# Three GNN layers on one core: half of the prologue's counts on ScalarE, clears from SyncE, 24 row gathers in flight, and two units at the head of each layer round taken by one-hot products

## The chip, the cores and the metric

The kernel runs on one core of one Trainium2 chip. Its time is the device time of one execution in microseconds; the number before is the median of three runs. The profiled execution is a separate one, with its own time.

## What is computed

200,000 edges, sorted by destination, link 6,250 nodes of 64 features. Three message layers run first, on `h = relu(layernorm(x))`, then one softmax aggregation with a two-layer network. Cut to what matters:

```
for l in range(3):
    m_in = concatenate([x[dst], x[src], edge_attr])        # 200000 x 144
    m = relu(m_in @ msg_w[l] + msg_b[l])
    agg = segment_sum(m, dst)                              # 6250 x 64
    x = relu(concatenate([x, agg]) @ upd_w[l] + upd_b[l])
...
msg = relu(x[src]) + EPS
w = softmax of msg * t over the edges of each dst
out = segment_sum(msg * w, dst) + x;  relu(out @ W1 + b1) @ W2 + b2
```

## The kernel before

The edge list is padded and cut into two halves that run side by side on the two halves of the partitions, and each half into 196 **units** of 512 edges. A unit needs three summands per edge: the destination's row (constant over a run of edges, so the row is put in `start_rows` only where a node's run starts, loaded into `V`, turned on TensorE into `psV` and filled along the run by a scan on VectorE, L1287), the edge attributes (`At`, a product with `wc` into `psB`, L1000 and L1005) and the source's row. VectorE adds them (L1297), ScalarE takes the relu (L768), VectorE sums along the runs by a second scan (L1304), TensorE turns the sums (`turn_sums`, L976), ScalarE copies and stores them (`store`).

The source's row comes in one of two ways. A **fetched** unit takes eight indirect DMAs of GpSimd (`fetch`, L649) from `table` into one of ten slots of `G`, and TensorE turns them into `psB` (L1009). A **dense** (picked) unit takes no gather: for each of the 49 blocks of nodes a one-hot tile `oh` (128 x 1026) is made, 43 of 49 on VectorE (`hot`, L1255) and 6 on ScalarE (L752, L756, a pair for each), and TensorE multiplies it with three bf16 `pieces` of the table (`pick`, L967, 6 matmuls a block). `oh` has 14 slots.

A **lap** is six units, five fetched and one dense, whose 49 picks are spread over the six. A layer round is 16 turns of two laps, and after them `TAIL` = 4 fetched units. Each engine has its own stream in this order. SyncE's stream (`load_unit`) loads `At` and `V` unit by unit; at the last unit of each lap it first waits for the lap's last gather and loads the indices of the lap after next (`load_layer_idx`), so that `At` of that last unit, which TensorE uses together with that of the unit before it, is loaded after that wait.

Between two rounds lies the **seam**: GpSimd gathers the sums of all nodes (49 DMAs, L687), the update and the new table are computed group by group, GpSimd scatters the rows of `start_rows` (49 DMAs, L659), gets one seam row, and starts to fetch.

The **prologue**: SyncE loads the inputs and stores the `keep` mask; VectorE counts for each of the 49 columns of nodes how many rows of 256 edges end before it (L1158, 49 passes over 784 values), then comes the layer norm, then 49 gathered rows of `dst` are counted (L634 on GpSimd, L1203 on VectorE, a ring of four) with the table's groups (L1192) between them. `upto` and `before` go through DRAM, from them come `start_i` and `end_i`, and GpSimd scatters. ScalarE issues the 32 clears of `start_rows` meanwhile (L740, three in flight, each 1617 KB). GpSimd waits for all clears (`all_cleared`) before its first scatter.

Of the kernel before, what the change touches and what calls it, by code (L numbers as in the profile page):

```python
# [21 lines left out]
P = 128  # L22
N = 6250
D = 64
# [17 lines left out]
TAIL = 4  # L42
UNITS = TURN * TURNS
assert LAYER_TURN * LAYER_TURNS + TAIL == UNITS
# [13 lines left out]
FIRST_COPY = 16  # L58
assert FIRST_COPY + NG <= CLEARS and 3 * NG <= NT
# [72 lines left out]

def layer_steps(x):

    return range(sum(LAYER_PICKS[:x]), sum(LAYER_PICKS[:x + 1]))
# [13 lines left out]
LATE_HOTS = LAYERS * LAYER_LAPS * (NT - len(ON_ACT)) + sum(a not in ON_ACT for a in layer_steps(0))  # L149
# [12 lines left out]
def build(nc, x, src, src_rows, layer_src, layer_rows, src_seam, dst, dst_before, dst_last, attr, msg_w, msg_b, upd_w, upd_b, w1, b1, w2, b2, t, out):  # L162
    with ExitStack() as ctx:  # L163
# [57 lines left out]
        row_i = sb("row_i", [P, NT], I32)  # L221
        upto = sb("upto", [P, NT])
# [53 lines left out]

        def message_bank(j):
            return psD if dense(j) else psM[slot(j) % 3]
# [29 lines left out]
        row_got = [sem(f"row_got{i}") for i in range(4)]  # L308
# [38 lines left out]
        dve_turn = sem("dve_turn")  # L347
        idx_ready = [sem(f"idx_ready{q}") for q in range(LAPS)]
# [60 lines left out]
        layer_keep_l = keep_d[:, 0:(LAYER_LAPS + 1) * LAYER_LAP * UE].rearrange("h (l e) -> h l e", e=LAYER_LAP * UE)  # L409
# [26 lines left out]
        def _(sp):  # L436
# [17 lines left out]

            sp.wait_ge(keep_ready, 1)
# [11 lines left out]
            sp.wait_ge(upto_ready, 1)  # L467
            sp.dma_start(bounds_d[1:NP + 1].rearrange("(p c) -> p c", p=P), upto[:, :]).then_inc(bounds_stored, 16)
            sp.wait_ge(bounds_stored, 32)
            sp.dma_start(before[:, :], bounds_d[0:NP].rearrange("(p c) -> p c", p=P)).then_inc(bounds_loaded, 16)  # L470
# [4 lines left out]
            def load_layer_keep(n, q):  # L475
                for h in range(2):
                    sp.dma_start(keep[D * h:D * h + D, q, 0:LAYER_LAP * UE],
                                 layer_keep_l[h, n].partition_broadcast(D)).then_inc(keep_loaded[q], 16)

# [14 lines left out]
            def round_edges(l):  # L494
# [13 lines left out]

                sp.wait_ge(seam_got, l * 16 + 16)
# [3 lines left out]
                def load_unit(u, w, j):  # L513

                    x = j % LAYER_LAP
                    sp.wait_ge(b_ready, freed(w, 4 + x % 2))
                    sp.dma_start(At[attr_rows(x), j // 2 % 2, :], attr_u[u]).then_inc(attr_ready[j // 2 % 2], 16)
                    sp.wait_ge(v_turned, freed(w, 2))
                    for h in range(2):
                        sp.dma_start(V[:, j % 2, :, h, :], start_u[h, u]).then_inc(v_ready[j % 2], 16)  # L520

                with sp.Fori(0, LAYER_TURNS) as i:
                    for j in range(LAYER_TURN):
                        w, q, x = l * UNITS + i * LAYER_TURN + j, j // LAYER_LAP, j % LAYER_LAP
                        if x == 2:
                            sp.wait_ge(away_ready, (l * LAYER_TURNS + i) * LAPS + (q + 1))
                            sp.sem_inc(sp_turn, 1)
                            load_layer_near(i * LAPS + (q + 1))
# [9 lines left out]
                        load_unit(i * LAYER_TURN + j, w, j)  # L538
                for j in range(TAIL):
                    load_unit(UNITS - TAIL + j, l * UNITS + (UNITS - TAIL + j), j)  # L540
                if not isinstance(l, int):
                    sp.wait_ge(gathered[TAIL - 1], l * (layer_fetches(TAIL - 1) * 128) + layer_fetches(TAIL - 1) * 128)
                    load_layer_idx(0, 0)
                    sp.wait_ge(s_ready, l * UNITS + (UNITS + CREDIT))
                    load_layer_keep(0, 0)
# [7 lines left out]
            load_layer_near(0)  # L553
            load_layer_keep(0, 0)
# [11 lines left out]
            sp.wait_ge(away_ready, LAYERS * LAYER_LAPS + 1)  # L566
# [14 lines left out]
            def turn(i, last=False):  # L581
                for q in range(LAPS - 1 if last else LAPS):
# [3 lines left out]
                    sp.wait_ge(away_ready, i * LAPS + (LAYERS * LAYER_LAPS + q + 2))  # L586
# [33 lines left out]
        def _(pool):  # L620
# [10 lines left out]
            for c in range(NT):  # L631
                if c >= 4:
                    pool.wait_ge(row_counted, c - 3)
                pool.indirect_dma_start(  # L634
                    out=G[:, c % 4].rearrange("p k h f -> p (k h f)")[:, 0:ROW].bitcast(I32), out_offset=None, in_=dst_rows,
                    in_offset=bass.IndirectOffsetOnAxis(ap=row_i[:, c:c + 1], axis=0)).then_inc(row_got[c % 4], 16)
# [17 lines left out]
            def round_edges(l):  # L654
# [15 lines left out]
                def layer_fetch(i, j):  # L670
                    q = j // LAYER_LAP
                    fetch(l * UNITS + i * LAYER_TURN + j, LAYER_TURN, (l * (LAYER_TURNS + 1 - q) + i) * 16 + 16, q,
# [41 lines left out]
        def _(act):  # L714
            act.wait_ge(zero_ready, 1)
            act.wait_ge(last_loaded, 16)
            act.wait_ge(dst_loaded, 32)
            act.wait_ge(x_loaded, 16)
            zeros = So[:, :, :].rearrange("p r f -> p (r f)")[:, 0:ZW].unsqueeze(1)
# [17 lines left out]
            for q in range(CLEARS):  # L737
                if q >= 3:
                    act.wait_ge(*clear_marks[q - 3])
                act.dma_start(clear_v[:, 2 * q:2 * q + 2, :], zeros.broadcast_to([P, 2, ZW])).then_inc(clear_marks[q][0], 16)  # L740
                if q == FIRST_COPY - 1:
                    act.wait_ge(var_ready, 1)
                    nc.scalar.activation(std[:, :], var[:, :], ACT.Sqrt).then_inc(std_ready, 1)
                if FIRST_COPY <= q < FIRST_COPY + NG:
                    columns(tab_turned, tab_copied, psN, table_columns, 0, q - FIRST_COPY, tab_mult)

# [12 lines left out]
            def hots(t, q, x):  # L759
                for a in layer_steps(x):  # L760
                    if a in ON_ACT:
                        hot(t * LAPS + q, q, a)

            def round_edges(l):
# [15 lines left out]

                with act.Fori(0, LAYER_TURNS) as i:
                    for j in range(LAYER_TURN):
                        u = i * LAYER_TURN + j
                        message(l * UNITS + u, j)
                        ti, tj = layer_after(l * LAYER_TURNS + i, j)
                        hots(ti, tj // LAYER_LAP, tj % LAYER_LAP)
                        if j > 0:
                            store(i * LAYER_TURN + (j - 1), l * UNITS + i * LAYER_TURN + (j - 1), j - 1)
                    store(i * LAYER_TURN + (LAYER_TURN - 1), l * UNITS + i * LAYER_TURN + (LAYER_TURN - 1), LAYER_TURN - 1)
# [50 lines left out]
            def front(i, j):  # L840

                v, r, q, x = i * TURN + j, j % 2, j // LAP, j % LAP
                if dense(j):
                    act.wait_ge(oh_used, i * (LAPS * NT) + ((LAYERS * LAYER_LAPS + q + 1) * NT + CREDIT))
# [4 lines left out]
                if x == 0:  # L849
                    act.wait_ge(keep_loaded[q], i * 32 + (LAYERS * (LAYER_TURNS + 1 - q) * 32 + 32))  # L850
# [59 lines left out]
        def _(pe):  # L910
# [50 lines left out]
            def pick(q, a, made, count):  # L961
# [3 lines left out]
                for s in range(PIECES):  # L965
                    for h in range(2):
                        ins = pe.matmul(psD[D * h:D * h + D, :], pieces[:, a, s, :], oh[:, n, h, 0:UE],  # L967
                                        start=(a == 0 and s == 0), stop=False, skip_group_check=True)
# [10 lines left out]
            def round_edges(l):  # L979
# [5 lines left out]
                def turn_unit(w, j, fetches):  # L985

                    r, x = j % 2, j % LAYER_LAP
                    e = j // 2 % 2
                    pe.wait_ge(v_ready[r], (w - j) * 16 + 32 * (j // 2) + 32)
                    pe.wait_ge(filled, freed(w, 2))  # L990
                    for k in range(K):
                        ins = pe.transpose(by_k(psV[r][:, :], k), V[:, r, k].rearrange("p h f -> p (h f)"), ident[:, :])  # L992
                        if layer_dense(j) and k == 0:
                            ins.then_inc(b_ready, 1)
                    ins.then_inc(v_turned, 1)

                    if x % 2 == 0:
                        pe.wait_ge(attr_ready[e], (w - j) * 8 + 32 * (j // 4) + 32)
# [547 lines left out]
```

## Time and profile before

| | us |
|---|---|
| median of three runs | 7436.58 (7435.89 to 7437.96) |
| the profiled execution | 7433.14 |
| its span | 7430.7 |
| busy: TensorE / VectorE / GpSimd / ScalarE | 6140.4 / 6256.4 / 5456.8 / 2832.5 |
| GpSimd in `fetch` (L649), 5280 DMAs | 5040.4 busy, 1632.4 idle before them |

The span is that of the engines' instructions; the profiled execution's own time is 2.4 us more. Busy time counts no register, branch, semaphore and DMA-issuing instructions. An engine's idle time stands with the instruction that it came before, and with what released it; "issue" means that nothing which the profile shows was waited for.

### The profile page before, as it was taken

The numbers are of one execution on the slowest core, as the hardware profiler recorded it, in microseconds if no ns is written. First come the engines' busy times: TensorE is split into PE (matmuls) and PEld (weight loads), VectorE is DVE, ScalarE is ACT, GpSimd is POOL, SyncE is SP. The second block draws the span as 40 slices with busy tenths as digits, with TensorE's granted clock in tenths as the row PEclk, the third lists the DMA queues.
The fourth block names the chain that finished last, engine by engine and source line by source line (L and its number), as shares of the span: only waits on it lengthen the run. The fifth ranks groups of instructions, "written<-read, shape, count | busy, mean of one in ns | idle before, by whom it ended". The sixth has DMA issues, their size and how long they took to land. (4 is left out here: it accounts for less than half of the span.)

```text
span 7430.7 us, 152436 instructions
## 1 busy us (share of the span) xinstructions
PE 6140.4 (83%) x47395; PEld 3438.7 (46%) x47395; DVE 6256.4 (84%) x9206; ACT 2832.5 (38%) x4082; POOL 5456.8 (73%) x5684
## 2 busy tenths in 40 slices
PE   2599999999489999999759999999966777787777
PEld 2255555555245555555435555555533444444444
DVE  6599999999379999999739999999977888888886
ACT  0133333333133433333313333333424555555553
POOL 2777777777777777777777777777767777777774
PEclk9999999999699999999869999999977888888886
DMA  8344444444244444444424444444433444444442
GB/s 351 80 115 118 115 116 117 119 114 113 54 112 114 117 116 119 111 116 118 99 62 116 117 118 112 115 119 114 117 74 109 132 131 131 132 131 131 131 131 87
DMA packets 1183330, 881.64 MB, mean 119 GB/s; under 512 B 804243, under 2 KB 956502, under 8 KB 1182998
## 3 DMA queue, kind: packets, MB, share of 16 engines
q1 hardware_dynamic: 738022, 325.45, 16.9%
q0 software_dynamic: 182384, 192.74, 14.2%
q10 hardware_dynamic: 262720, 361.38, 13.5%
q14 instruction: 156, 1.28, 0.1%
q8 instruction: 48, 0.79, 0.0%
HBM read 504.60 MB, written 374.35 MB: 118 GB/s over the span
## 5 line engine op out<-in xcount | busy, mean ns | idle before, releaser
L649 POOL DMA_INDIRECT G<-table,idx x5280 | 5040.4, 955 | 1632.4 <-issue 1628.7
L967 PE MATMUL psN<-oh,pieces 128*64 128x512 bf16 x36456 | 4216.9, 389 | 1.8 <-DVE big L1430 1.8
L1255 DVE TENSOR_SCALAR oh<-away 128x1026 bf16<-128x1026 int16 (+1 forms) x5507 | 3070.6, 620 | 105.7 <-PE psN L967 32.6
L967 PEld LDWEIGHTS psN<-oh,pieces 128*64 128x64 bf16 x36456 | 2063.8, 112 | 1919.0 <-issue 187.1
L768 ACT ACTIVATE psN<-pre 128x512 f32<-128x512 f32 x588 | 353.9, 602 | 3055.8 <-DVE pre L1297 2936.7
L1287 DVE TENSOR_TENSOR_SCAN afill<-keep,afill,psV 128x512 f32<-128x512 uint8 x588 | 747.7, 1272 | 199.2 <-PE psV L992 195.4
L1304 DVE TENSOR_TENSOR_SCAN sT<-keep,sT,psN 128x512 f32<-128x512 uint8 x588 | 747.2, 1271 | 42.2 <-ACT psN L768 40.9
L752 ACT ACTIVATE apart<-away,lane_minus 128x1026 bf16<-128x1026 int16 x577 | 654.8, 1135 | 40.0 <-DVE away L1247 40.0
L756 ACT ACTIVATE oh<-apart 128x1026 bf16<-128x1026 bf16 x577 | 612.6, 1062 | 129.6 <-PE psN L967 71.5
L992 PE MATMUL psV<-ident,V 128*128 128x128 f32 x2352 | 389.4, 289 | 246.0 <-DMA V<-start_rows 246.0
L1000 PE MATMUL psB<-At,wc 32*128 32x512 f32 x588 | 371.6, 715 | 241.6 <-DMA At<-attr 240.7
L976 PE MATMUL psS<-ident,sT 128*128 128x128 f32 x2364 | 417.7, 303 | 118.1 <-DVE sT L1304 118.1
L1297 DVE TENSOR_TENSOR pre<-afill,psB 128x512 f32<-128x512 f32 x492 | 337.9, 687 | 203.6 <-PE psB L1009 187.2
L992 PEld LDWEIGHTS psV<-ident,V 128*128 128x128 f32 x2352 | 250.2, 142 | 484.3 <-issue 484.3
L976 PEld LDWEIGHTS psS<-ident,sT 128*128 128x128 f32 x2364 | 348.7, 209 | 142.5 <-DVE sT L1304 80.5
L1009 PEld LDWEIGHTS psB<-ident,G 128*128 128x128 f32 x1968 | 232.0, 149 | 295.8 <-issue 249.6
L775 ACT ACTIVATE So<-psS 128x512 f32<-128x512 f32 x588 | 341.1, 580 | 68.6 <-issue 61.1
L1009 PE MATMUL psB<-ident,G 128*128 128x128 f32 x1968 | 337.3, 298 | 35.8 <-DMA G<-table,idx 35.8
L1418 DVE TENSOR_TENSOR_SCAN big<-psV,big,pre 128x512 f32<-128x512 f32 x196 | 251.7, 1284 | 25.6 <-ACT pre L852 15.8
L863 ACT ACTIVATE big<-big 128x512 f32<-128x512 f32 x196 | 123.7, 631 | 367.7 <-issue 190.9
L877 ACT ACTIVATE So<-psS 128x512 f32<-128x512 f32 x196 | 116.2, 593 | 384.1 <-PE psV L1082 384.0
L1432 DVE TENSOR_TENSOR_SCAN afill<-psS,afill,big 128x512 f32<-128x512 f32 x196 | 249.5, 1273 | 0.0
(150 smaller groups left out, 4070.1 us busy)
## 6 DMA issues: line engine op xcount, KB each, us to landing
V<-start_rows SPq DMA_DIRECT2D x1176, 128.0 KB
sums<-So ACTq DMA_DIRECT2D x1176, 128.0 KB
numden<-So ACTq DMA_DIRECT2D x392, 256.0 KB
G<-table,idx POOLq DMA_INDIRECT x5280
start_rows<-So ACTq DMA_DIRECT2D x32, 1617.0 KB, 12.2
maxima<-big ACTq DMA_DIRECT2D x196, 256.0 KB
near<-layer_rows SPq DMA_DIRECT2D x97, 513.0 KB
keep<-keep_d SPq DMA_DIRECT2D x198, 192.0 KB
```

What stands on the lines that cost most here:

```text
L649: pool.indirect_dma_start(out=G[:, g, k, h, :], out_offset=None, in_=table, in_offset=bass.IndirectOffsetOnAxis(ap=idx[:, q, c + 2 * k + h ...
L752: nc.scalar.activation(apart[:, :, 0:NEAR // 3], away_rows(q, False), ACT.Abs, bias=lane_minus[:, a:a + 1]).then_inc(apart_ready, 1)
L756: nc.scalar.activation(hot_rows(oh_at(q, a), False), apart[:, :, 0:NEAR // 3], ACT.Relu, bias=1.0, scale=-1.0).then_inc(oh_act, 1)
L768: nc.scalar.activation(psK[:, :], pre[:, j % 2, :], ACT.Relu).then_inc(m_ready, 1)
L967: ins = pe.matmul(psD[D * h:D * h + D, :], pieces[:, a, s, :], oh[:, n, h, 0:UE], start=(a == 0 and s == 0), stop=False, skip_group_check= ...
L976: ins = pe.transpose(psS[r][:, k * P:(k + 1) * P], by_k(sT[:, r, :], k), ident[:, :])
L992: ins = pe.transpose(by_k(psV[r][:, :], k), V[:, r, k].rearrange("p h f -> p (h f)"), ident[:, :])
L1000: pe.matmul(psB[r][:, :], wc[attr_rows(x), :], At[attr_rows(x), e, :], start=True, stop=False)
L1009: ins = pe.matmul(by_k(psB[r][:, :], k), G[:, layer_slot(j), k].rearrange("p h f -> p (h f)"), ident[:, :], start=False, stop=(k == K - 1) ...
L1255: ts(hot_rows(oh_at(q, a), late), away_rows(q, late), float(a), None, ALU.is_equal).then_inc(oh_ready, 1)
L1287: nc.vector.tensor_tensor_scan(afill[:, r, :], kept, psV[r][:, :], afill[:, 1 - r, UE - 1:UE], ALU.mult, ALU.add).then_inc(filled, 1)
L1304: nc.vector.tensor_tensor_scan(sT[:, r, :], kept, psK[:, :], sT[:, 1 - r, UE - 1:UE], ALU.mult, ALU.add).then_inc(s_ready, 1)
```

## The change

The prologue: ScalarE counts the last 24 of the 49 columns by the sum of a sign (VectorE turns this sum into the count), VectorE the first 25. The clears move from ScalarE's stream to SyncE's: three before the stores of the mask, 29 after them. The ring of gathered rows has 24 places instead of four. The stores and loads of the bounds move from SyncE to ScalarE.

The layer round: `HEAD` = 2 units at its start are picked, with no fetch, their products going into `psB[0]` and `psB[1]`; `TAIL` goes from 4 to 2. SyncE loads the two units' attributes and the next two `near` rows before it waits for the seam row. Each layer makes one-hot tiles for 34 laps instead of 32, and fetches 162 units instead of 164. The order of attribute slots is turned by one pair, and the head's mask has a load of its own.

```diff
-TAIL = 4
+HEAD = 2
+TAIL = 2
+HOT_LAPS = HEAD + LAYER_LAPS
+EARLY_CLEARS = 3
+DVE_ROWS = 25
+ROW_SLOTS = 24
 # SyncE, prologue
+            sp.wait_ge(zero_ready, 1)
+            for q in range(EARLY_CLEARS):
+                clear(q)
             sp.wait_ge(keep_ready, 1)
...
             sp.dma_start(bounds_d[0:1].rearrange("(a b) -> a b", a=1), zero_col[:, :]).then_inc(bounds_stored, 16)
-            sp.wait_ge(upto_ready, 1)
...
+            for q in range(EARLY_CLEARS, CLEARS):
+                clear(q)
 # SyncE, layer round
+                for j in range(HEAD):
+                    load_attr(j, l * UNITS + j, j, 0)
+                for n in range(1, HEAD + 1):
+                    sp.wait_ge(away_ready, l * HOT_LAPS + n)
+                    load_layer_near(n)
                 sp.wait_ge(seam_got, l * 16 + 16)
...
+                for j in range(HEAD):
+                    load_starts(j, l * UNITS + j, j)
 # GpSimd
             for c in range(NT):
-                if c >= 4:
-                    pool.wait_ge(row_counted, c - 3)
+                if c >= ROW_SLOTS:
+                    pool.wait_ge(row_counted, c - ROW_SLOTS + 1)
 # ScalarE, prologue
+            act.wait_ge(last_loaded, 16)
+            act.wait_ge(nodes_ready, 1)
+            for c in range(DVE_ROWS, NT):
+                act.wait_ge(rows_counted, c - DVE_ROWS)
+                nc.scalar.activation(row_wide(afill), row_wide(pre).bitcast(I32), ACT.Sign, scale=-1.0, bias=node_half[:, c:c + 1],
+                                     accum_out=row_f[:, c:c + 1]).then_inc(rows_counted, 1)
...
+            act.wait_ge(upto_ready, 1)
+            act.dma_start(bounds_d[1:NP + 1].rearrange("(p c) -> p c", p=P), upto[:, :]).then_inc(bounds_stored, 16)
 # ScalarE, layer round
+                for x in range(1, LAYER_LAP):
+                    hots(l * HOT_LAPS, 0, x)
+                for x in range(LAYER_LAP):
+                    hots(l * HOT_LAPS + 1, 1, x)
+                hots(l * HOT_LAPS + HEAD, 0, 0)
+                for j in range(HEAD):
+                    message(l * UNITS + j, j)
+                    store(j, l * UNITS + j, j)
 # TensorE, layer round
+                pe.wait_ge(attr_ready[0], l * (8 * UNITS) + 32)
+                pe.wait_ge(pre_ready, freed(l * UNITS, 1))
+                attr_pair(0, 0, psB)
+                for r in range(HEAD):
+                    for a in range(NT):
+                        layer_pick(l * HOT_LAPS + r, r, a, psB[r])
+                for r in range(HEAD):
+                    w = l * UNITS + r
+                    turn_starts(w, r, True)
+                    turn_sums(w - 1, 1 - r)
+                pe.wait_ge(pre_ready, done(l * UNITS + (HEAD - 1)))
 # VectorE, prologue
-            for c in range(NT):
+            for c in range(DVE_ROWS):
...
+            dve.wait_ge(rows_counted, NT - DVE_ROWS)
+            step(nc.vector.tensor_scalar(row_f[:, DVE_ROWS:NT], row_f[:, DVE_ROWS:NT], 0.5, ROWS / 2, ALU.mult, ALU.add))
 # VectorE, layer round
+                first = l * HOT_LAPS
+                spread(first + 1, 1)
+                layer_hots(first, 0, range(LAYER_PICKS[0], NT))
+                layer_hots(first + 1, 1, layer_steps(0))
+                dve.wait_ge(oh_ready, hots_made(first + 1, 0))
+                spread(first + HEAD, 0)
+                layer_hots(first + 1, 1, range(LAYER_PICKS[0], NT))
+                layer_hots(first + HEAD, 0, layer_steps(0))
+                for r in range(HEAD):
+                    w, kept = l * UNITS + r, keep[:, 1, r * UE:(r + 1) * UE]
+                    fill(w, r, kept)
+                    add(w, r, psB[r], first + r)
+                    total(w, r, kept)
```

## Rows read from the trace of the kernel before

**Rows 1.** Page, costliest groups: form, count | busy us, mean ns | idle before, releaser.
```profile
L649 POOL DMA_INDIRECT G<-table,idx x5280 | 5040.4, 955 | 1632.4 <-issue 1628.7
L1255 DVE TENSOR_SCALAR oh<-away 128x1026 bf16<-128x1026 int16 (+1 forms) x5507 | 3070.6, 620 | 105.7 <-PE psN L967 32.6
L752 ACT ACTIVATE apart<-away,lane_minus 128x1026 bf16<-128x1026 int16 x577 | 654.8, 1135 | 40.0 <-DVE away L1247 40.0
```
**Rows 2.** Timeline of TensorE in layer 1: start, us, instruction [idle before, releaser].
```profile
2314.73 0.69 PE L1000 MATMUL psB<-At,wc 32*128 32x512 f32 x1
...
2361.27 0.69 PE L1000 MATMUL psB<-At,wc 32*128 32x512 f32 x1
...
2397.19 1.22 PE L1000 MATMUL psB<-At,wc 32*128 32x512 f32 x1 [4.94 <-DMA At<-attr]
```
**Rows 3.** Windows: stretch, busy PE, PEld, DVE, ACT, POOL (count), granted clock, DMA share, GB/s.
```profile
2100.00:2500.00 400.00, 370.69 (x2993) 204.05 (x2992) 365.81 (x496) 154.76 (x192) 302.42 (x321) 0.97 0.47 116
...
6000.00:6400.00 400.00, 312.11 (x2458) 181.72 (x2454) 349.82 (x595) 203.93 (x365) 305.23 (x312) 0.88 0.45 132
```
**Rows 4.** Timeline of GpSimd at the seam from layer 0 to layer 1.
```profile
1904.62 0.94 POOL L687 DMA_INDIRECT nodes<-sums,end_i  x1 [11.92 <-DMA sums<-So]
...
2042.60 0.96 POOL L649 DMA_INDIRECT G<-table,idx  x1 [0.30 <-issue]
```
**Rows 5.** Timeline of VectorE at that seam.
```profile
1884.27 1.28 DVE L1304 TENSOR_TENSOR_SCAN sT<-keep,sT,psN 128x512 f32<-128x512 uint8 x1 [0.83 <-ACT psN L768]
...
1897.91 1.28 DVE L1304 TENSOR_TENSOR_SCAN sT<-keep,sT,psN 128x512 f32<-128x512 uint8 x1 [0.77 <-ACT psN L768]
...
2052.49 1.28 DVE L1287 TENSOR_TENSOR_SCAN afill<-keep,afill,psV 128x512 f32<-128x512 uint8 x1 [59.28 <-PE psV L992]
```
**Rows 6.** Timeline of TensorE behind that seam, the picks of one fetched unit.
```profile
2066.21 5.38 PE L967 MATMUL psN<-oh,pieces 128*64 128x512 bf16 x48
```
**Rows 7.** Timeline of VectorE in the prologue.
```profile
11.38 1.02 DVE L1158 SCALAR_TENSOR_TENSOR m<-pre,node_f,sT 128x784 f32<-128x784 int32 x1
...
98.96 0.48 DVE L1203 SCALAR_TENSOR_TENSOR m<-G,node_f,sT 128x256 f32<-128x256 int32 x1 [3.04 <-DMA G<-dst,row_i]
...
99.99 0.48 DVE L1203 SCALAR_TENSOR_TENSOR m<-G,node_f,sT 128x256 f32<-128x256 int32 x1 [0.53 <-DMA G<-dst,row_i]
...
172.90 0.21 DVE L1210 SCALAR_TENSOR_TENSOR upto<-row_f,upto 128x49 f32<-128x49 f32 x1
...
178.13 0.19 DVE L1224 CAST start_i<-tmp 128x49 int32<-128x49 f32 x1
```
**Rows 8.** Timeline of GpSimd in the prologue.
```profile
64.97 1.30 POOL L634 DMA_INDIRECT G<-dst,row_i  x1 [53.55 <-DVE row_i L1163]
...
85.66 0.94 POOL L634 DMA_INDIRECT G<-dst,row_i  x1 [13.08 <-DVE m L1203]
...
169.61 0.95 POOL L634 DMA_INDIRECT G<-dst,row_i  x1 [0.30 <-issue]
...
181.72 1.20 POOL L659 DMA_INDIRECT start_rows<-big,start_i  x1 [1.47 <-issue]
```
**Rows 9.** Source line L634: ns min/median/max, first and last start; time to landing.
```profile
L634 POOL DMA_INDIRECT G<-dst,row_i x49: 940/946/3503, 65.0 to 169.6; - x49
...
DMA to landing us min/median/max: 2.7/7.4/9.7
```
**Rows 10.** Source line L740, the clears, the same columns.
```profile
L740 ACTq DMA_DIRECT2D start_rows<-So x32: 378/378/1367, 13.9 to 146.8; - x32
...
DMA to landing us min/median/max: 6.9/12.2/15.0
```
**Rows 11.** Windows of the prologue, columns as in rows 3.
```profile
50.00:60.00 10.00, 0.00 (x0) 0.00 (x0) 9.64 (x21) 0.00 (x0) 0.00 (x0) 1.00 1.02 411
```
**Rows 12.** Timeline of SyncE in the prologue.
```profile
9.16 1.16 SPq L457 DMA_DIRECT2D keep_d<-big  x2
...
23.25 0.31 SPq L466 DMA_DIRECT2D bounds_d<-zero_col  x1
```

More of the change, by code:

```diff
@@ L57 @@
 CLEARS = 32
-FIRST_COPY = 16
-assert FIRST_COPY + NG <= CLEARS and 3 * NG <= NT
+EARLY_CLEARS = 3
+DVE_ROWS = 25
+ROW_SLOTS = 24
+assert 3 * NG <= NT
 EPS_LN = 1e-5
@@ L146, in hots_made @@
     return lap * len(mine) + (mine.index(a) + 1)
-LATE_HOTS = LAYERS * LAYER_LAPS * (NT - len(ON_ACT)) + sum(a not in ON_ACT for a in layer_steps(0))
+LATE_HOTS = LAYERS * HOT_LAPS * (NT - len(ON_ACT)) + sum(a not in ON_ACT for a in layer_steps(0))
 def oh_at(q, a):
@@ L307, in build @@
         rows_found = sem("rows_found")
-        row_got = [sem(f"row_got{i}") for i in range(4)]
+        row_got = [sem(f"row_got{i}") for i in range(ROW_SLOTS)]
+        nodes_ready = sem("nodes_ready")
+        rows_counted = sem("rows_counted")
         row_counted = sem("row_counted")
@@ L478, in load_layer_keep, with load_head_keep @@
                                  layer_keep_l[h, n].partition_broadcast(D)).then_inc(keep_loaded[q], 16)
+            def load_head_keep():
+                for h in range(2):
+                    sp.dma_start(keep[D * h:D * h + D, 1, 0:HEAD * UE],
+                                 keep_d[h, 0:HEAD * UE].partition_broadcast(D)).then_inc(keep_loaded[1], 16)
             def load_layer_near(n):
@@ L553, in _ @@
             load_layer_near(0)
+            load_head_keep()
             load_layer_keep(0, 0)
@@ L966, in pick @@
                     for h in range(2):
-                        ins = pe.matmul(psD[D * h:D * h + D, :], pieces[:, a, s, :], oh[:, n, h, 0:UE],
-                                        start=(a == 0 and s == 0), stop=False, skip_group_check=True)
+                        ins = pe.matmul(bank[D * h:D * h + D, :], pieces[:, a, s, :], oh[:, n, h, 0:UE],
+                                        start=(bank is psD and a == 0 and s == 0), stop=False, skip_group_check=True)
                 ins.then_inc(oh_used, 1)
@@ L1321, in round_edges @@
                             layer_hots(lap, nq, steps[:4])
-                            add(w, j, t * LAPS + q)
+                            add(w, r, psD, this)
                             layer_hots(lap, nq, steps[4:6])
@@ L1326, in round_edges @@
                         else:
-                            add(w, j, None)
+                            add(w, r, psB[r])
                             layer_hots(lap, nq, steps[:3])
@@ L1337, in round_edges @@
                     fill(w, j, kept)
-                    add(w, j, None)
+                    add(w, j, psB[j])
                     total(w, j, kept)
```

200 lines of the change are left out of this document (107 added, 93 removed).

## The prediction

> **What bounds the kernel now.** I read the costliest groups first. GpSimd's fetches are 5280 DMAs with 5040.4 us busy and 1632.4 us idle ahead of them, of which 1628.7 is "issue" [rows 1]: it waits for nobody, and 6672.8 / 5280 = 1.26 us is its pace, 1.25 inside a layer. A fetched unit is 8 of them, 10.0 us; a lap has five, 49.9 us. TensorE is busier by share but has room: from the attribute product of one lap's first unit to that of the next it took 46.5 us where hardly anything stopped it, 2314.73 to 2361.27 [rows 2]. In the lap behind it TensorE stands 4.94 us at `At` of the lap's fifth and sixth unit. That load lies in SyncE's stream behind the wait for the lap's last gather, so this idle time is GpSimd's pace seen from TensorE. Busy shares of 93% for TensorE and 91% for VectorE at a granted clock of 0.97 [rows 3] do not speak against it: they are of one lap's 49.9 us, and 3.4 us of slack remain.
>
> So each layer goes by GpSimd: 164 units, 1640 us, and then the seam. In the seam GpSimd is again on the path: its last gather's unit is summed at 1897.91 and the gathers of sums start at 1904.62 after 11.92 us idle [rows 4, 5]; from there 49 gathers and 49 scatters run back to back, and fetching starts at 2042.60. VectorE sits idle for 59.28 us in it, TensorE as well [rows 5].
>
> The prologue's chain is: counts on VectorE from 11.38 to 64.97, layer norm, gathered rows counted until 172.90, indices at 178.13, first scatter at 181.72 [rows 7, 8].
>
> **The change, the layers.** Two units of each layer lose their fetches: GpSimd's stream gets 2 x 10.0 = 20.0 us shorter. What ends last then? The last fetch of the seam shown ended at 1904.62 - 11.92 = 1892.7, and without two units ends at 1872.7. TensorE and VectorE were not waiting for the tail's first two units: in the trace VectorE sums the second of them from 1884.27 and the fourth from 1897.91 [rows 5]. After the change the second is the last. Its own chain (picks of the last lap, then two units) doesn't get shorter, so the seam starts 1897.91 - 1884.27 = 13.6 us earlier and not 20. That is the term per seam; the lower bound is 10, if the tail's chain also loses its warm start, the upper bound the 20.0. Three seams: 40.9 us.
>
> What is added must be hidden. The head is 98 picks. At 5.38 us for eight [rows 6] they take TensorE 66 us. VectorE makes 86 of the 98 tiles at 0.62 us, 53 us, and ScalarE 12 at twice 1.14, 27 us [rows 1], both below TensorE. The cover is the scatter. The pieces are ready at 2052.49 - 59.28 = 1993.2 (the end of VectorE's last work before its idle time, rows 5), attributes and the next `near` rows some 6 us later because SyncE issues them behind the table's stores; from 2000 the picks run to 2066, with a slow start of the clock to about 2070. Before, TensorE took the first unit's starts at 2051. So the picks outlast their cover by about 19 us, and the two units then go through fill, add, relu and sum one after the other. Two such units took 13.6 us in the tail with a wait for a gather in them; without it I take 9. The loop starts at about 2079 instead of 2051. This lateness isn't paid: GpSimd starts to fetch at 2042.60 as before, and its ten slots hold 100 us of its work. TensorE's own lap ends at 2079 + 46.5 = 2126, some 12 us behind GpSimd's pace, and it gains 3.4 us in each lap: four laps of 32. A price appears only if the lateness is over 32 x 3.4 = 109 us. SyncE's next indices, loaded at the first lap's end, are needed at 2042.6 + 100 = 2143 and issued by 2110. Queued on VectorE behind the new wait for `near` are the tiles of 90 blocks; TensorE has eight tiles (5.4 us) in hand when it starts, so up to 5 us are hidden there, and above that it is lateness again.
>
> **The change, the prologue.** VectorE's counts: 25 x 1.09 = 27 us, the pace from (64.97 - 11.38) / 49 [rows 7, 8]. ScalarE's 24: one over 1026 values takes 1.14 us [rows 1], so over 784 I take 0.9 and 0.2 for the accumulator and the wait on itself, 26 us; bounds 22 and 36. Row numbers are ready at 40 instead of 65, and the layer norm ends at 61 instead of 85.
>
> The gathers: with four places the ring moved at (169.61 - 85.66) / 44 = 1.91 us, each landing after 7.4 us at the median [rows 8, 9]. Two issued together landed 1.03 us apart (counts at 98.96 and 99.99, rows 7): it was the latency that bound. With 24 places they are issued at GpSimd's 1.25 us. GpSimd is held while VectorE does some of the layer norm: the longest of the 49 took 3.50 us instead of 0.94 [rows 9]. I take 9 issued by 61, so the 49th at 61 + 50 = 111 and landed at 118. The table's 13 groups ran beside the counts before, and I take them to end with them again; 20 us more would still lie within the slack below. `upto` is at 120. Its way through DRAM took 3.5 of the 5.2 us from 172.90 to 178.13 with free DMA engines; under the clears two trips of up to 7.4 make it 15: the indices come at 137, and with the seam's parts 141.
>
> Were that all, the scatter would start 41 us earlier. But GpSimd also waits for all clears, and before they had slack: issued from 13.9 to 146.8, the last landed at 146.8 + 12.2 = 159 [rows 10]. A clear of 1617 KB at 411 GB/s [rows 11] is 4.03 us. 32 of them are 129, and 41 gathers of 128 KB at 0.32 are 13; that makes 142 of the 145 us seen, so the DMA engines are full and the clears can't be pressed. After: SyncE starts at 9, the first three land behind the loads at 13 + 12 = 25. Then come the stores of the mask and of its pad, one waiting for the other. Before, the two trips took from 9.16 to 23.25 [rows 12] under other traffic; now the DMA engines are otherwise empty, and I take 6 us, with 3 and 14 as bounds. Clears go on at 31.5, with bytes at 33. 29 x 4.03 = 117 and 49 gathers x 0.32 = 16 end at 166. The first scatter starts at 166 instead of 181.7: **15.7 us**, and not 41. What is late next is the index chain, 25 us below. Bounds of the term: 6 and 41.
>
> The stretch from first scatter to first fetch is unchanged. The mask's load of its own, two `near` loads a layer and the extra stores are SyncE's and ScalarE's issues in their idle stretches, at nothing; if that cover goes, each is 0.5 us of lateness in the sense above.
>
> **Sum:** 15.7 + 40.9 = 56.6 us. From the profiled 7433.1 that gives 7376.5. The median of the runs stands 3.4 us above the profiled execution, so I predict 7380 for the median.
>
> **A rule against the ring.** The two counts 1.03 us apart speak for a gather pace that the clears leave free. The Trainium skill, "DMA: Bandwidth & Descriptors", Queues, rings and completion order, says that a DMA engine takes turns between its queues by whole packets. By that rule 24 gathers in flight get one turn in two beside the clears, so that more in flight need not bring more. It depends on how long a turn of the clears is, and this trace has only short pairs for it. Its result is rival 2.
>
> **Rivals.**
> 1. The clears don't bind. If the gathers and the clears overlap better than bytes at one rate, or the gap at the mask is 3 us, the end of the clears moves towards 155 or the index chain's 141. For it: 145 us held a stall of some us. Against: the windows show a DMA share of 1.02 with 411 GB/s. Time: 7380 - 11 to - 25, 7355 to 7369.
> 2. The gathers share with the clears. At 2.3 us each, the slower side of the 1.91 seen, they land from 48 to 48 + 48 x 2.3 = 158, the indices stand at 179, the scatter starts at 179: gain 3 us, time 7393. It decides from (166 - 21 - 48) / 48 = 2.0 us on. The total pace of 1.91 is near; the 1.03 speaks against.
> 3. The tail's chain takes no part: all of 20 us per seam, 7380 - 19 = 7361. VectorE's row at 1884.27 speaks against.
> 4. TensorE becomes the bound and the kernel gets slower. The place is the lap: 46.5 us at a granted clock of 0.97 becomes 49.9 at 0.90, and beyond that each lap of the 96 pays. To eat the 57 us takes 0.6 us a lap, a clock of 0.89; at the 0.88 of the last round [rows 3] the lap would be 51.3 and the loss 96 x 1.3 = 127, less 57: 7507. For it: such clocks exist here, and TensorE gets 1764 more products. Against: they lie in the seams, where it stood still, and layers 0 to 2 show 0.97 throughout.
> 5. The change doesn't do what it says: the head stays off its cover because attributes or `near` come late, and lateness plus slack use up the gain of the seams; only the prologue remains, about 7421.
>
> **How the numbers follow.** Forecast 0.62 (own range 7364 to 7396), rival 1 0.12, rival 2 0.12, rival 3 0.05, rival 4 0.04, rival 5 0.05. The range 7352 to 7404 takes in rivals 1 to 3 and leaves out 4 and 5. About 0.2% (15 us) is what a measurement of this kernel can tell from no change. Faster: 0.91, with nearly all of the first four cases and rival 5's larger half; same 0.05; slower 0.04.
>
> **What would show it.** Right: first scatter at 160 to 172 with its wait ended by a clear; upto near 120; `fetch` still without waits; the attribute wait gone for some four laps of each layer and then back at 2.5 us a lap on average; the wait before the gathers of sums about 18 us instead of 11.92. Wrong: a first scatter released by VectorE's indices; GpSimd waiting for TensorE's slots early in a layer; a granted clock in the laps under 0.90.

## The result, and the profile after

The changed kernel takes 7387.27 us (median of four runs, 7380.14 to 7391.65) against 7436.24 before (median of four as well, 7432.49 to 7437.96): ratio 0.9933, interval 0.9921 to 0.9944, 49 us faster. 7380 was forecast, a gain of 57. The profiled execution took 7388.43 us with a span of 7386.4.

The page of the changed kernel, its costliest groups, columns as in [rows 1]:

```profile
L700 POOL DMA_INDIRECT G<-table,idx x5232 | 4997.5, 955 | 1617.8 <-issue 1611.1
L1337 DVE TENSOR_SCALAR oh<-away 128x1026 bf16<-128x1026 int16 (+1 forms) x5765 | 3234.5, 623 | 124.8 <-PE psN L1026 35.4
L1057 PE MATMUL psB<-At,wc 32*128 32x512 f32 x984 | 366.7, 684 | 327.7 <-DMA At<-attr 246.2
```

GpSimd still waits for nobody inside the layers: 48 fetches fewer, the same 955 ns, and 1611.1 of the 1617.8 us idle are "issue". TensorE's wait for `At` is 246.2 us in all (240.7 before), 32.6 of them ahead of the heads of layers 1 and 2. In the laps it is back by a layer's end, so TensorE has caught up with GpSimd by then. It comes back at once in layer 0, behind six laps in layer 1 and behind two in layer 2, where four were forecast. The granted clock over the laps is 0.97 in each of the three layers. (That 984 products stand in one line is a matter of the program's text: two lines of the kernel before have become one.)

The share of each stretch shows in GpSimd's timeline at the points where it goes on to another job; of the changed kernel:

```profile
39.54 1.30 POOL L685 DMA_INDIRECT G<-dst,row_i  x1 [28.28 <-DVE row_i L1245]
...
136.78 0.43 POOL L689 PARTITION_ALL_REDUCE seam_all<-seam_part  x1 [25.40 <-DVEq L1316]
...
170.13 1.20 POOL L710 DMA_INDIRECT start_rows<-big,start_i  x1 [32.91 <-issue]
...
244.12 0.95 POOL L700 DMA_INDIRECT G<-table,idx  x1 [0.30 <-issue]
...
1881.26 0.94 POOL L738 DMA_INDIRECT nodes<-sums,end_i  x1 [19.42 <-DMA sums<-So]
...
2021.80 0.96 POOL L700 DMA_INDIRECT G<-table,idx  x1 [0.30 <-issue]
...
3658.57 0.94 POOL L738 DMA_INDIRECT nodes<-sums,end_i  x1 [19.02 <-DMA sums<-So]
...
5432.13 0.94 POOL L738 DMA_INDIRECT nodes<-sums,end_i  x1 [17.07 <-DMA sums<-So]
```

Against the kernel before, whose first scatter is in [rows 8] and whose first seam in [rows 4] (its two later seams started at 3692.28 and 5479.50 and its first fetch came at 255.07):

| point | before | after | ahead | gained in the stretch |
|---|---|---|---|---|
| first scatter | 181.72 | 170.13 | 11.6 | 11.6 |
| first fetch | 255.07 | 244.12 | 11.0 | -0.6 |
| sums of layer 0 | 1904.62 | 1881.26 | 23.4 | 12.4 |
| first fetch of layer 1 | 2042.60 | 2021.80 | 20.8 | -2.6 |
| sums of layer 1 | 3692.28 | 3658.57 | 33.7 | 12.9 |
| first fetch of layer 2 | 3830.43 | 3797.25 | 33.2 | -0.5 |
| sums of layer 2 | 5479.50 | 5432.13 | 47.4 | 14.2 |
| last gathers | 7349.23 | 7305.58 | 43.7 | -3.7 |

The first scatter waits 32.91 us behind the last index work, and the profile writes "issue" there. The releaser has to be read elsewhere. The source line of the clears, of the changed kernel:

```profile
L482 SPq DMA_DIRECT2D start_rows<-So x32: 372/372/1927, 7.5 to 155.8; - x32
its engine sat idle before it (us, times) until:
who waited for it (us, times):
  POOL start_rows L710: 32.9, 1
```

And its windows about the mask's stores and the end of the clears, columns as in [rows 3]; the DMA share is the last column but one:

```profile
20.00:25.00 5.00, 0.00 (x0) 0.00 (x0) 4.86 (x9) 4.84 (x11) 0.00 (x0) 1.00 1.02 418
25.00:30.00 5.00, 0.00 (x0) 0.00 (x0) 4.82 (x11) 4.84 (x11) 0.00 (x0) 1.00 0.31 121
30.00:35.00 5.00, 0.00 (x0) 0.00 (x0) 4.85 (x10) 4.87 (x9) 0.00 (x0) 1.00 0.35 135
35.00:40.00 5.00, 0.00 (x0) 0.00 (x0) 4.46 (x11) 4.67 (x9) 0.46 (x1) 1.00 1.02 415
```

Some 7 us of full traffic are missing between 25 and 35 us, while SyncE waits for the mask and its pad. Apart from that the engines are full from 15 to 165 us. The clears themselves end later than they did: the last is issued at 155.8 and was issued at 146.8 before [rows 10].

The head, TensorE's timeline of the changed kernel at the seam from layer 0 to layer 1 ([rows 5, 6] stood there before):

```profile
1981.86 2.08 PE L1057 MATMUL psB<-At,wc 32*128 32x512 f32 x4 [18.41 <-DMA At<-attr]
1983.87 65.71 PE L1026 MATMUL psB<-oh,pieces 128*64 128x512 bf16 x588
2049.51 0.66 PE L1049 MATMUL psV<-ident,V 128*128 128x128 f32 x4
...
2057.28 1.11 PE L1049 MATMUL psV<-ident,V 128*128 128x128 f32 x4 [1.99 <-DVE pre L1378]
```

The 588 products run in one piece, 65.71 us for the 66 forecast, in the time of the scatter. The first unit of the loop comes 35.5 us behind the first fetch, where 36.4 was forecast. In layer 0 it is 20.6 us, in layer 2 27.3.

### The profile page after: what moved, and what is told of

It is laid out like the page before. It is cut to its first block and busy times, and to the rows that moved or that the text cites. A ratio compares the mean times of both kernels' runs of the same rounds, so it can differ in the third digit from the quotient of the medians.

```text
span 7386.4 us, 157168 instructions
## 1 busy us (share of the span) xinstructions
PE 6334.9 (86%) x49135; PEld 3554.4 (48%) x49135; DVE 6398.1 (87%) x9424; ACT 2938.5 (40%) x4203; POOL 5423.0 (73%) x5636
## 3 DMA queue, kind: packets, MB, share of 16 engines
q10 hardware_dynamic: 254304, 308.44, 11.9%
## 5 line engine op out<-in xcount | busy, mean ns | idle before, releaser
L700 POOL DMA_INDIRECT G<-table,idx x5232 | 4997.5, 955 | 1617.8 <-issue 1611.1
L1337 DVE TENSOR_SCALAR oh<-away 128x1026 bf16<-128x1026 int16 (+1 forms) x5765 | 3234.5, 623 | 124.8 <-PE psN L1026 35.4
L1384 DVE TENSOR_TENSOR_SCAN sT<-keep,sT,psN 128x512 f32<-128x512 uint8 x588 | 747.4, 1271 | 51.2 <-ACT psN L819 47.4
L807 ACT ACTIVATE oh<-apart 128x1026 bf16<-128x1026 bf16 x613 | 650.8, 1062 | 279.0 <-PE psB L1026 156.2
L803 ACT ACTIVATE apart<-away,lane_minus 128x1026 bf16<-128x1026 int16 x613 | 696.2, 1136 | 73.2 <-DVE away L1329 69.0
L1057 PE MATMUL psB<-At,wc 32*128 32x512 f32 x984 | 366.7, 684 | 327.7 <-DMA At<-attr 246.2
L1035 PE MATMUL psS<-ident,sT 128*128 128x128 f32 x2364 | 414.5, 301 | 133.8 <-DVE sT L1384 133.8
L826 ACT ACTIVATE So<-psS 128x512 f32<-128x512 f32 x588 | 341.2, 580 | 92.3 <-issue 65.0
L1057 PEld LDWEIGHTS psB<-At,wc 32*128 32x128 f32 x984 | 93.7, 192 | 384.3 <-DMA At<-attr 234.5
L1161 PE MATMUL psS<-ident,sT 128*128 128x128 f32 x784 | 157.0, 327 | 141.7 <-DVE sT L1530 117.8
L1513 DVE TENSOR_TENSOR_SCAN big<-psV,big,pre 128x512 f32<-128x512 f32 x196 | 251.7, 1284 | 25.6 <-ACT pre L911 15.7
```

The source lines that it names most:

```text
L700: pool.indirect_dma_start(out=G[:, g, k, h, :], out_offset=None, in_=table, in_offset=bass.IndirectOffsetOnAxis(ap=idx[:, q, c + 2 * k + h ...
L803: nc.scalar.activation(apart[:, :, 0:NEAR // 3], away_rows(q, False), ACT.Abs, bias=lane_minus[:, a:a + 1]).then_inc(apart_ready, 1)
L807: nc.scalar.activation(hot_rows(oh_at(q, a), False), apart[:, :, 0:NEAR // 3], ACT.Relu, bias=1.0, scale=-1.0).then_inc(oh_act, 1)
L1035: ins = pe.transpose(psS[r][:, k * P:(k + 1) * P], by_k(sT[:, r, :], k), ident[:, :])
L1057: pe.matmul(bank[:, :], wc[attr_rows(x + c), :], At[attr_rows(x + c), e, :], start=(bank is not psD), stop=False, skip_group_check=True)
L1337: ts(hot_rows(oh_at(q, a), late), away_rows(q, late), float(a), None, ALU.is_equal).then_inc(oh_ready, 1)
```

## The experiments

The theory after the result: two effects that add, both read at GpSimd. The prologue is worth the 11 us by which the clears end earlier than the indices did, whatever the counts and the ring save; the layers are worth what remains when 20 us of fetches go and TensorE's and VectorE's chain of the last two units takes over the layer's end. The rivals: that one part carries all, that the index chain sets the scatter, that TensorE's lateness has a price.

Where a kernel is compared with the changed one, the changed one's median is 7386.15, from the first experiment. The first four kernels ran on one chip, the next four and the last three on two others. The kernel before, run beside each group, had medians of 7434.8, 7436.1 and 7434.0, so some 2 us of a difference between groups can be the chip's.

**1. The parts.** The changed kernel again, its layer rounds under the prologue of before, and its prologue over the layer rounds of before, on one chip with the kernel before (7434.76).

> The changed kernel as it is, for reference beside the other three. Expected 49 us below the kernel before (7387), within 5 us; first scatter of start_rows at 170 us, the wait ahead of the first gather of sums 17 to 19 us in each of the three seams.

> The layer rounds of the change with the prologue of before. Theory (two effects that add): the layers are worth what the trace shows less the prologue, 49 - 11 = 38 us; first fetch at 255 us as before, each seam 12 to 14 us earlier. The rival, that the head's gain needs the earlier start or that the prologue's gain is lost later, gives 49 or under 30 us.

```diff
 # a_head_only: SyncE's, ScalarE's and VectorE's prologue as before
+DVE_ROWS = NT
+ROW_SLOTS = 4
...
+            for q in range(CLEARS):
+                if q >= 3:
+                    act.wait_ge(*clear_marks[q - 3])
+                act.dma_start(clear_v[:, 2 * q:2 * q + 2, :], ...)
```

> The prologue of the change with the layer rounds of before. Theory: first scatter at 168 to 171 us, first fetch 11 us earlier than before, and the whole kernel 11 us faster (7425), since everything behind goes by GpSimd's own pace. Rival: what starts earlier waits later, 0 us; or the index chain was the bound, 40 us.

```diff
 # a_prologue_only: the kernel before, with
+EARLY_CLEARS = 3
+DVE_ROWS = 25
+ROW_SLOTS = 24
...
```

| kernel | median | lowest to highest | ratio, interval |
|---|---|---|---|
| again | 7386.15 | 7385.48 to 7388.69 | 0.9933, 0.9920 to 0.9947 |
| head only | 7399.02 | 7393.22 to 7400.74 | 0.9948, 0.9935 to 0.9962 |
| prologue only | 7423.90 | 7422.12 to 7425.98 | 0.9984, 0.9975 to 0.9994 |

By the medians the head is worth 35.7 us and the prologue 10.9, together 46.6 of 48.6. The two effects add. Expected were 38 and 11.

The traces show more scatter than these sums. With the head alone the three seams came 12.9, 9.4 and 10.7 us earlier, where 12 to 14 was expected of each; their waits were 19.00, 22.50 and 20.74 us (experiment 5 has what differs). With the prologue alone the first scatter and the first fetch in GpSimd's timeline are:

```profile
167.58 1.20 POOL L676 DMA_INDIRECT start_rows<-big,start_i  x1 [29.16 <-issue]
...
240.88 0.95 POOL L666 DMA_INDIRECT G<-table,idx  x1 [0.31 <-issue]
```

That is 14.2 us ahead of the kernel before at the first fetch, where 11 was expected, and of these 8.5 are left at the last gathers. So it is partly chance that the median's 10.9 meets the 11.

**2. What bounds the first scatter.** Four kernels, each with one edit to the changed one.

> The changed kernel with the waits for the mask's stores and its pad taken out of the way of the clears: clears 3 to 6 go out before SyncE waits for the mask's store, and it waits for the pad behind the last clear. Theory (the clears' bytes bound the first scatter): the DMA engines' gap between 25 and 35 us closes, the first scatter starts 6 to 8 us earlier, at 163, and the kernel is 6 to 8 us faster than the changed one. Rival (the clears don't bind, the index chain or a wait behind it does): no difference.

```diff
-            sp.wait_ge(keep_stored, 32)
-            for h in range(2):
-                sp.dma_start(...).then_inc(keep_padded, 16)
-            sp.wait_ge(keep_padded, 32)
             for q in range(EARLY_CLEARS, CLEARS):
                 clear(q)
+                if q == 2 * EARLY_CLEARS:
+                    sp.wait_ge(keep_stored, 32)
+                    for h in range(2):
+                        sp.dma_start(...).then_inc(keep_padded, 16)
+            sp.wait_ge(keep_padded, 32)
```

7377.17 us (7375.02 to 7386.65), ratio 0.9925, interval 0.9912 to 0.9939: 9.0 us under the changed kernel by the medians. Its windows, and its first scatter in GpSimd's timeline:

```profile
25.00:30.00 5.00, 0.00 (x0) 0.00 (x0) 4.82 (x11) 4.87 (x9) 0.00 (x0) 1.00 1.04 412
30.00:35.00 5.00, 0.00 (x0) 0.00 (x0) 4.86 (x9) 4.84 (x11) 0.00 (x0) 1.00 1.00 410
```

```profile
163.39 1.20 POOL L711 DMA_INDIRECT start_rows<-big,start_i  x1 [28.08 <-issue]
```

The gap is closed and the scatter starts at the expected 163, 5.5 to 6.7 us ahead of the two profiled executions of the changed kernel (168.88 and 170.13). These 5.5 to 6.7 are what the edit is shown to be worth. The 9.0 of the medians is less firm: three of the five runs took 7375 to 7377 us and two 7384.57 and 7386.65, and the waits in the seams differ from one execution to the next (below).

> The changed kernel with 40 clears instead of 32, the last eight over the first eight's rows again. Theory (the clears bind, each 4.03 us): the first scatter starts 32 us later, at 202, and the kernel is 32 us slower than the changed one (7419). Rival (the index chain binds and the clears end in its shadow): within 3 us.

```diff
-CLEARS = 32
+CLEARS = 40
-                sp.dma_start(clear_v[:, 2 * q:2 * q + 2, :], ...
+                sp.dma_start(clear_v[:, 2 * (q % 32):2 * (q % 32) + 2, :], ...
```

7419.66 us, ratio 0.9978, interval 0.9967 to 0.9988: 33.5 us above the changed kernel, for 32 expected. GpSimd's timeline of this kernel:

```profile
201.19 1.20 POOL L710 DMA_INDIRECT start_rows<-big,start_i  x1 [64.18 <-issue]
```

> The changed kernel with all 49 counts on VectorE again. Theory: row numbers 25 us later, indices at 160 instead of 135, still ahead of the clears' end at 170: no difference (under 2 us) to the changed kernel. Rival (halving the counts is what the prologue gains by): all of the 11 us lost or 25 us slower.

```diff
-DVE_ROWS = 25
+DVE_ROWS = NT
-            dve.wait_ge(rows_counted, NT - DVE_ROWS)
-            step(nc.vector.tensor_scalar(row_f[:, DVE_ROWS:NT], ...))
```

7386.82 us (7383.47 to 7394.66), ratio 0.9933, interval 0.9919 to 0.9947. Nothing, as the theory said. The index chain ends 25 us later and is still in front of the clears, by 7.47 us; GpSimd's timeline of this kernel:

```profile
161.78 0.43 POOL L689 PARTITION_ALL_REDUCE seam_all<-seam_part  x1 [24.84 <-DVEq L1314]
169.68 1.20 POOL L710 DMA_INDIRECT start_rows<-big,start_i  x1 [7.47 <-issue]
```

> The changed kernel with four places in the ring of row gathers. Theory: the gathers go at 1.9 us behind the layer norm at 60, the last is counted at about 150, indices at 168, first scatter at 170 to 174: 0 to 4 us slower than the changed kernel. Rival (the ring is what the prologue gains by): 10 us and more.

```diff
-ROW_SLOTS = 24
+ROW_SLOTS = 4
```

7389.47 us (7387.95 to 7398.80), ratio 0.9942, interval 0.9929 to 0.9956: 3.3 us above the changed kernel by the medians (2.0 by the gains over the kernel before), inside the expected 0 to 4. Its trace has the index chain as the bound, a little later than expected; GpSimd's timeline:

```profile
175.36 0.43 POOL L689 PARTITION_ALL_REDUCE seam_all<-seam_part  x1 [22.33 <-DVEq L1316]
177.26 1.20 POOL L710 DMA_INDIRECT start_rows<-big,start_i  x1 [1.47 <-issue]
```

The wait ahead of the scatter is 1.47 us, the same as in [rows 8], and comes from the index work alone. So the ring is the half of the prologue's edit that brought the chain under the clears, and the counts on ScalarE bring nothing as long as the clears last until 170. What would become of the ring's 24 places with the clears out of the way was not tried. Nor was the ring alone with the clears left to ScalarE. Before, they were issued there until 146.8, and with all counts on VectorE the indices stand at 162; by these two numbers such a kernel might scatter earlier than 170 (an estimate, no run shows it).

**3. Whether TensorE's lateness costs.** One kernel with a shorter head, one with a longer.

> The changed kernel, the 98 picks of each head with one of the three bf16 pieces (196 products instead of 588; the output lacks the other two pieces' share there). Theory (lateness of TensorE at the layer's start is not paid, since GpSimd sets the pace): VectorE's tiles then set the head's end, 53 us instead of 66, the loop starts 10 us or more earlier, and the time does not change (under 3 us). Rival (the picks outlast their cover at a price): 10 to 13 us in each layer, 30 to 40 in all.

```diff
-                        layer_pick(l * HOT_LAPS + r, r, a, psB[r])
+                        layer_pick(l * HOT_LAPS + r, r, a, psB[r], range(1))
```

7384.71 us (7380.62 to 7385.82), ratio 0.9930, interval 0.9916 to 0.9943: 1.4 us under the changed kernel by the medians. TensorE's timeline of this kernel, at the seam to layer 1:

```profile
1974.71 2.08 PE L1057 MATMUL psB<-At,wc 32*128 32x512 f32 x4 [18.43 <-DMA At<-attr]
...
2037.41 1.11 PE L1049 MATMUL psV<-ident,V 128*128 128x128 f32 x4 [1.61 <-DVE pre L1378]
```

Its first fetch came at 2020.28, so the loop begins 17.1 us behind it instead of 35.5. In layer 0 it is 16.0 instead of 20.6 and in layer 2 15.1 instead of 27.3. That is 4.6, 18.4 and 12.1 us less lateness, 35 in all, and the time moves by 1 to 3 us, where a lateness that is paid would have moved it by 35. So the lateness is free as far as these runs can tell.

> The changed kernel, each pick of the head with six products instead of three (the pieces twice; the output holds that share twice). The head's picks take TensorE 131 us instead of 66, the loop starts about 101 us behind the first fetch. Theory (lateness is free up to GpSimd's ten slots, 100 us, and up to what the laps' slack of 3.4 us gives back, 109 us): GpSimd waits for slots for the first time, some 5 to 15 us in each layer, the attribute wait returns only at the layer's end, and the kernel is 15 to 50 us slower than the changed one, far under the 3 x 66 = 198 us that are added. Rival (the head is on the path): 198 us slower.

```diff
+                        layer_pick(l * HOT_LAPS + r, r, a, psB[r], [0, 1, 2, 0, 1, 2])
```

7456.77 us (7445.73 to 7459.37), ratio 1.0027, interval 1.0015 to 1.0038, 71 us above the changed kernel. Far under the 198 us of added picks, but above the 15 to 50 expected. GpSimd's waits over the whole run of this kernel (line waited for: us in total, times, longest):

```profile
POOL G L700 <- issue: 1612.7, 5210, 24.6
POOL nodes L738 <- DMA sums<-So: 85.8, 3, 44.0
POOL start_rows L710 <- issue: 76.6, 147, 32.1
POOL big L759 <- DMA numden<-G: 45.4, 1, 45.4
POOL nodes L738 <- issue: 43.6, 143, 0.3
POOL G L700 <- DMA idx<-layer_src: 40.3, 8, 16.8
```

Two prices show. GpSimd waits 40.3 us for `idx`: 38.8 of it are three waits, one at each layer's third lap. SyncE loads that lap's indices only after the starts of units that TensorE turns late, so the indices and not the ten slots are the first limit. And the waits for the sums grow from 55.5 to 85.8 us, nearly all of it in layer 2, where one wait is 44.0: there TensorE didn't catch up in 32 laps, while in layers 0 and 1 its attribute wait came back after some 21 and 22. The loop started 83.4, 93.0 and 90.5 us behind the first fetch in the three layers, where 101 was expected, so the bound of 109 us of free lateness was too wide. The granted clock was 0.96 from 3950 to 4600 us, in layer 2, and 0.99 in the like stretches of layers 0 and 1 (350 to 1000, 2150 to 2800). By an estimate from a lap's 46.5 us, 3% of clock is 1.4 us a lap or some 45 in 32 laps, enough for a wait that is longer by 27. Why the clock was lower is open.

**4. The seam.** In the last layer, which loads no mask for a next one, the wait for the sums was 17.07 us and not 19.42 and 19.02.

> The changed kernel with the four loads of the next layer's mask moved behind the load of the seam's sum on SyncE. Theory (those loads delay the last stores of the sums; in the last layer, which loads no next mask, the wait before the gathers of sums is 17.07 us and not 19.42 and 19.02): the waits of the first two seams fall to about 17 us and the kernel is 4 us faster than the changed one. Rival (the 2 us are something else): no difference in the waits.

```diff
-                    sp.wait_ge(s_ready, l * UNITS + (UNITS + CREDIT))
-                    load_head_keep()
-                    load_layer_keep(0, 0)
                 for r in range(2):
                     sp.wait_ge(s_stored[r], ...)
                 sp.dma_start(seam_sum[:, :], ...)
+                if not isinstance(l, int):
+                    sp.wait_ge(s_ready, l * UNITS + (UNITS + CREDIT))
+                    load_head_keep()
+                    load_layer_keep(0, 0)
```

7382.64 us (7380.57 to 7386.74), ratio 0.9932, interval 0.9919 to 0.9946: 3.5 us under the changed kernel by the medians (2.8 by the gains over the kernel before), for 4 expected. The runs overlap: the changed kernel's nine reach from 7380.14 to 7391.65. So the time agrees with the theory and does not show it; the waits do. The waits of its first two seams are 17.45 and 17.69 us; the one of the second in GpSimd's timeline:

```profile
3651.08 0.94 POOL L738 DMA_INDIRECT nodes<-sums,end_i  x1 [17.69 <-DMA sums<-So]
```

> The changed kernel with the pad's wait behind the clears and the mask's loads behind the seam: 9 us of the first, measured, and 4 us of the second, expected: 7373.

7373.14 us (7370.34 to 7380.74), ratio 0.9920, interval 0.9906 to 0.9933. This is the fastest of the kernels run, 13 us under the changed one and 61 under the one before. That it meets the expected 7373 so closely is chance, as its runs spread over 10 us and its three waits for the sums were 19.60, 17.50 and 20.28.

**5. Why the seams differ.** The third seam of `c_keep_behind_seam` waited 20.24 us although no edit touched it. The changed kernel run again had 23.11 us in its second seam; TensorE's timeline of that run ahead of it:

```profile
3610.82 5.38 PE L1026 MATMUL psN<-oh,pieces 128*64 128x512 bf16 x48
3616.13 0.66 PE L1049 MATMUL psV<-ident,V 128*128 128x128 f32 x4
3620.97 1.05 PE L1057 MATMUL psB<-At,wc 32*128 32x512 f32 x1 [4.19 <-DMA At<-attr]
...
3624.72 6.98 PE L1026 MATMUL psN<-oh,pieces 128*64 128x512 bf16 x48
3631.63 0.66 PE L1049 MATMUL psV<-ident,V 128*128 128x128 f32 x4
3632.12 0.64 PE L1035 MATMUL psS<-ident,sT 128*128 128x128 f32 x4
3632.70 6.02 PE L1026 MATMUL psN<-oh,pieces 128*64 128x512 bf16 x54
```

TensorE caught up with GpSimd, stood 4.19 us, and did the next eight picks in 6.98 us instead of 5.38. Its granted clock was 1.00 (2.4 GHz) from 3610 to 3620, 0.60 from 3620 to 3626, 0.75 from 3624 to 3632, both a mixture of 1.2 and 2.4 GHz, and 1.00 again from 3632 to 3640. It does so in some laps and not in others [rows 2]. Where it falls into a layer's last lap, the two last units come that much later. I read the attribute wait of the last lap and the wait for the sums in 30 seams of ten traces (nine kernels). In seams with the mask's loads, waits for `At` of 0.5 to 2.0 us went with waits for the sums of 19.0 to 19.6 us (11 seams), and waits of 4.1 to 4.3 with 22.5 to 23.4 (5 seams). In seams without them it was 16.9 to 18.0 us (7 seams, `At` under 1.6) against 18.5 to 20.7 (7 seams, `At` 2.3 to 4.4). This is a count over traces; no kernel was run that moves the phase by itself.

## Why the prediction was right, and where it was off

- **GpSimd's pace bounds the layers, and the fetches of two units are 20.0 us.** As forecast: between the first fetch and the last GpSimd took 1637.6 us before and 1617.7 after in layer 0. Experiment 3 shows it from the other side.
- **The last two units' chain gives back part: 13.6 us a seam.** 12.4, 12.9 and 14.2 were measured, 39.5 for 40.9, so rival 3 with its 20 fell. The wait ahead of the sums was to be "about 18 us" and is 19.42, 19.02 and 17.07. What the step left out is in experiments 4 and 5: two us of mask loads beside the last stores, and a phase of 3 to 4 us. That GpSimd's last gathers had hidden the phase before is my reading; the three waits of the one trace of the kernel before were alike, 11.92, 11.99 and 11.48.
- **The head is hidden, at a lateness that costs nothing.** The step held, with picks of 65.71 us and a loop start at 35.5 for 36.4 us. That these two are so close is partly chance. The picks were to start 42.6 us ahead of the first fetch and take 70 with the slow start of the clock; they started 37.9 ahead and took 65.7, slow start (0.67 from 1984 to 1990) and all. Its outer bounds did not hold: the first limit is the index load and not the slots, and 90.5 us of lateness were not given back in layer 2. Rival 4 fell with the clock of 0.97 in the laps. (Its own sum is slightly off: 46.5 us at 0.97 become 50.1 at 0.90, not 49.9.)
- **The prologue: row numbers at 40, `upto` at 120, indices with the seam at 141.** Measured 39.5, 118.7 and 137.2, the last gather issued at 110.4 for 111. The ring ran at GpSimd's own pace beside full clears, so rival 2 fell: turns between the queues, which is what the prediction took from the Trainium skill, "DMA: Bandwidth & Descriptors", Queues, rings and completion order, were no limit for the gathers here. How long a turn of the clears is, no run here shows.
- **The clears bind: first scatter at 166.** The mechanism held (experiment 2, four kernels), so rival 1 fell; the size was 4 us too good: 170.13 in this execution and 168.88 in the next. SyncE reached the fourth clear at 32.5 for 31.5, and the last clear, issued at 155.8, landed about 14 us later for 12, with SyncE's loads of indices, `near` and mask issued right behind it. The term was 15.7 and measured 11.0 to the first fetch. With the prologue alone, where the pad's wait ended 2 us sooner and the fourth clear went out at 30.2, it was 14.2 to the first fetch and 10.9 by the medians.
- **What no step had:** 3.7 us between the last seam and the last gathers and 3.1 in two seams. From the late round's first fetch to the last one of its gathers the changed kernel shows 1845.6 us, the kernel before 1841.7, and the eleven experiments' traces 1841.6 to 1845.3. So the 3.7 are within what executions of the same code differ by, and their cause is open. Of the 3.1, 1.6 are a longer wait for the last scatter to land in the first seam (3.58 us for 2.03); in the experiments' traces it is 2.39 at most.

So 56.6 us were forecast, and from one profiled execution to the other it was 44.7 (7433.1 less 7388.4), by the medians 49.0. Of the 11.9 between the profiled executions and the forecast 4.7 lie in the clears' term, 1.4 in the tails and 6.8 in what no step had, less 1.0 won back behind the last seam's gathers.

## What to carry to other kernels

Where several chains meet at one wait, work out the end of each before costing a cut in one of them. Here the index chain lost some 44 us and the kernel got 11 of them, because the clears, which had not been on the path before, ended only 11 us ahead of where the chain had ended and 33 behind where it went. Part of that is the change's own doing: the last clear was issued 9 us later than before, and the wait for the mask and its pad accounts for 5.5 to 6.7 of it (experiment 2). Where one engine's issue pace sets the time, lateness of another engine is free until that engine's slack or the first queue shared with it is used up, so moving work from the pacing engine into the other's idle seam pays, up to the chain that is next at the end. And a stream that waits for a small store between large transfers leaves the DMA engines empty: put the wait behind the transfers.

## What the runs showed of the hardware

While VectorE worked through two 3136-element `tensor_tensor` instructions of the layer norm (L1254 and L1255), GpSimd's indirect DMAs took 3.50 and 3.15 us instead of 0.95, and beside the reduction behind them 0.95. A third took 4.96, beside a `tensor_tensor` (L1260) and the f32 `tensor_scalar` behind it (L1261), to whose end it lasted. GpSimd's timeline of the changed kernel:

```profile
42.40 0.95 POOL L685 DMA_INDIRECT G<-dst,row_i  x1 [0.30 <-issue]
43.65 3.50 POOL L685 DMA_INDIRECT G<-dst,row_i  x1 [0.30 <-issue]
47.45 3.15 POOL L685 DMA_INDIRECT G<-dst,row_i  x1 [0.31 <-issue]
50.90 0.95 POOL L685 DMA_INDIRECT G<-dst,row_i  x1 [0.30 <-issue]
```

The Trainium skill, "SBUF — State Buffer", Who interferes with whom, says that a `tensor_tensor` with both inputs in SBUF contends with GpSimd's reads and that a `tensor_reduce` does not contend. These rows agree with both, for the issue of indirect DMAs. The one-hot `tensor_scalar` in bf16, of which VectorE does thousands, left the fetches at 0.95 us.

A gather of 128 rows of 1 KB landed 7.8 us after its issue at the median beside full clears. With 24 places in the ring the gathers went at 1.25 us each all the same, with four at 1.9. The 24 are places and not gathers in flight: at 1.25 us and 7.8 us to landing some six are under way at a time (an estimate from the two), and the other places hold rows that VectorE has not counted yet.
